# Four fused attention layers on eight cores: the per-engine orders of steps are rewritten

**Profile.** The page is one execution under the profiler, slowest core; times in us unless marked ns, Lnnn a source line. Parts: engine busy times, 40 slices in busy tenths (PEclk is TensorE's granted clock), DMA queues, the critical chain, the costliest instruction groups (busy, mean ns, idle before and its releaser), DMA issues.

```text
span 468.4 us, 5976 instructions; the slowest of 8 cores (460.3 to 468.4 us)
## 1 busy us (share of the span) xinstructions
PE 410.1 (88%) x2220; PEld 197.8 (42%) x2220; DVE 271.1 (58%) x530; ACT 177.5 (38%) x323; POOL 69.9 (15%) x91
## 2 busy tenths in 40 slices
...
GB/s 168 200 325 58 220 0 60 47 47 127 285 113 100 61 165 17 146 286 131 0 0 111 210 49 36 19 8 62 68 1 44 48 47 1 2 13 14 11 0 45
DMA packets 32257, 39.16 MB, mean 84 GB/s; under 512 B 4236, under 2 KB 22660, under 8 KB 32100
## 3 DMA queue, kind: packets, MB, share of 16 engines
...
## 4 chain that ended last, share of the span: by engine, by line
PE 69%; DVE 15%; ACT 5%; DMA 4%; issue 3%; SPq 2%; POOL 1%; DVEq 0%; ACTq 0%; POOLq 0%
PE PS L431 19%; PE PS L634 9%; PE PS L599 6%; PE PS L728 6%; PE PS L572 5%; DVE M L1062 4%; PE PS L650 4%; PE PS L693 2%; DVE JK L1056 2%; PE PS L604 2%; DVE P L1085 2%; ACT P L888 2%; PE PS L436 2%; PE PS L605 1%; DMA X<-in_x 1%
## 5 line engine op out<-in xcount | busy, mean ns | idle before, releaser
L888 ACT ACTIVATE P<-PS 128x512 f32<-128x512 f32 x168 | 94.0, 594 | 52.8 <-PE PS L599 32.6
L1062 DVE TENSOR_REDUCE M<-PS 128x2 f32<-128x1024 f32 x80 | 94.7, 1217 | 17.1 <-PE PS L572 14.0
L572 PE MATMUL PS<-K,Q 97*128 97x512 bf16 (+1 forms) x128 | 46.3, 470 | 17.7 <-DMA Q<-T 6.4
L634 PE MATMUL PS<-P,V 128*32 128x512 f32 (+1 forms) x448 | 54.1, 572 | 1.6 <-ACT P L888 1.6
L599 PE MATMUL PS<-Q,K 100*128 100x512 bf16 (+1 forms) x128 | 44.8, 400 | 2.0 <-ACT P L888 1.2
L1100 DVE RECIPROCAL SS<-PS 128x512 f32<-128x512 f32 (+1 forms) x8 | 20.5, 2556 | 19.7 <-PE PS L650 19.7
L1002 DVE SCALAR_TENSOR_TENSOR F<-PS,cols,T 128x256 f32<-128x256 f32 (+1 forms) x21 | 11.2, 533 | 35.5 <-ACT T L847 35.5
L572 PEld LDWEIGHTS PS<-K,Q 97*128 97x128 bf16 (+1 forms) x128 | 12.0, 109 | 44.3 <-DVE M L1062 18.1
L599 PEld LDWEIGHTS PS<-Q,K 100*128 100x128 bf16 (+1 forms) x128 | 11.2, 98 | 44.9 <-ACT P L888 34.4
L1056 DVE CUSTOM_DVE_ANT_0 JK<-PS,MK 128x256 f32<-128x256 f32 x64 | 27.1, 423 | 2.8 <-POOL MKT L1292 0.6
L862 ACT ACTIVATE MT<-PS 12x512 bf16<-12x512 f32 (+2 forms) x16 | 7.6, 475 | 55.4 <-PE PS L590 55.3
...
...
...
## 6 DMA issues: line engine op xcount, KB each, us to landing
...
```

What stands on the lines that cost most here:

```text
L572: x = e.matmul(PS[:, b, :], t.Q[0:rows_, hd, qt * 128:qt * 128 + 128], t.K[0:rows_, hd, :], start=True, stop=True)
L634: x = e.matmul(PS[32 * m:32 * m + 32, 6, 0:w], lhs, rhs, start=(j == 0), stop=(j == (1 if y == "2" else 3)), tile_position=(0, 32 * m), sk ...
L888: e.activation(to, x, ACT.Exp, scale=t.scale).then_inc(q.sem("act.exp", st), 1)
L1062: x = e.tensor_reduce(m[:, qt, 2 * h:2 * h + 2], PS[:, b0:b1 + 1, :], AX.X, ALU.max)
```

**Timings so far.**

- three executions: 500.22, 525.11 and 470.25 us
- the profiled execution, and its span on the slowest core: 470.25 us, 468.4 us
- spans of the eight cores: 460.3 to 468.4 us
- mean granted TensorE clock of the cores: 0.930 to 0.960
- busy on the slowest core: VectorE, ScalarE, GpSimd: 271.1, 177.5, 69.9 us
- `w_mlp_w1`, four DMAs of 1024 KB, issued from 113.16 us: 8.7 us from issue to landing (median)
- 0 to 24 us: TensorE busy, DMA share: 10.25 us, 0.81
- 262 to 285 us: TensorE busy, DMA share: 18.36 us, 0.27

**Task.**

```python
# layer 0: 16 heads of 16, 512 queries, 512 keys
attn = softmax(where(kv_mask, (q * scale) @ k, -inf))
mean, ex2 = attn @ v, attn @ (v * v)
x = (masked_instance_norm(x) * sqrt(relu(ex2 - mean * mean)) + mean) * mask
# layer 1: 16 heads of 32, 256 latent rows, 256 context rows + the latents as keys
o = softmax(masked(q @ kmat / DH)) @ v
o = rmsnorm(o @ out_w + out_b + latents, postnorm_w)
x = gelu(o @ mlp_w1 + mlp_b1) @ mlp_w2 + mlp_b2 + latents      # 512 -> 2048 -> 512
# layer 2: 32 query heads and 8 key heads of 16, an additive mask
x = layer_norm(softmax(q @ k * scale + mask) @ v @ Wo + bo + x)
# layer 3: 16 heads of 16, 512 queries, 512 keys, position codes, layer norms
r = softmax(Q @ K / 4) @ V @ Wo + layer_norm(x + pos)
x = gelu(layer_norm(r) @ W1 + b1) @ W2 + b2 + r
```

**Change tried.** The five lists of steps are replaced. They hold the same steps, and nothing else of the file is altered, so the operations and transfers are the same ones; which PSUM bank and which waits a step gets follow from the new lists. The diff is cut to the stretches that move most:

- GpSimd issues the loads of the transposed context, layer 1's key weights and the bias rows ahead of building the identity (`0.start`); before, they stood behind the first projections. SyncE issues `0.load` ahead of the columns, and the mask row ahead of the stacks.
- SyncE issues `1.w1` (the MLP's first weights) after `1.turn 3`, before ahead of `1.klat 0`.
- ScalarE: the load of the square-root table for layer 1 (`1.table 0`) stands in layer 0; `1.yt` stands ahead of the squares, and `1.bc` ahead of the Gelu table. In layer 2's end `3.bc` and `3.qp` stand ahead of the exponential table.
- TensorE runs all of `fc1` before `3.ktr`, `2.k` and `fc2`.
- GpSimd scales the masks of layer 2 (`2.mask`) ahead of `3.vones` and the biases, before between `2.q 0` and `2.q 1`.

```diff
     "pe": """
...
-        1.vals 3 1-2, 1.sums 3 0, 1.vals 3 3, 1.early 1 0, 1.f1 0 0, 1.f1 1 0, 1.yt 0 0, 1.yt 1 0, 2.k 0 0, 1.bc 0 0,
-        1.fc1 0 0, 1.fc1 1 0, 1.fc1 2 0, 1.fc1 3 0, 1.fc1 4 0, 1.fc1 5 0, 3.ktr 0 0, 3.ktr 1 0, 1.fc2 0 0, 1.fc1 6 0,
-        1.fc2 1 0, 1.fc1 7 0, 1.fc2 2 0, 1.fc2 3 0, 1.fc2 4 0, 3.proj 0 1, 1.fc2 5 0, 1.fc2 6 0, 1.fc2 7 0, 3.proj 1 1,
...
+        1.early 0 0, 1.vals 3 2, 1.sums 3 0, 1.vals 3 3, 1.early 1 0, 1.f1 0 0, 1.f1 1 0, 1.yt 0 0, 1.yt 1 0, 1.fc1 0 0,
+        1.fc1 1 0, 1.bc 0 0, 1.fc1 2 0, 1.fc1 3 0, 1.fc1 4 0, 1.fc1 5 0, 1.fc1 6 0, 1.fc1 7 0, 3.ktr 0 0, 3.ktr 1 0,
+        2.k 0 0, 1.fc2 0 0, 3.proj 0 1, 1.fc2 1 0, 1.fc2 2 0, 1.fc2 3 0, 1.fc2 4 0, 1.fc2 5 0, 1.fc2 6 0, 1.fc2 7 0,
...
     "act": """
-        0.start 0 0, 0.proj 0 0-1, 0.proj 1 0, 0.x 0 0, 0.proj 1 1, 0.turn 0 0, 1.kctx 0 0, 0.sc 0 0-9, 0.turn 1 0,
...
-        1.sc 1 5-7, 1.sc 2 0-3, 1.turn 3 0, 1.out 1 0, 1.sc 2 4-7, 1.sc 3 0-2, 1.out 2 0, 1.sc 3 3-7, 1.table 0 0,
-        1.out 3 0, 1.f1b 0 0, 1.f1b 1 0, 1.root 0 0, 1.table 1 0, 1.yt 0 0, 1.bc 0 0, 1.fc1 0 0, 3.ktr 0 0, 1.fc1 1 0,
...
-        3.qroot 0 0, 2.table 1 0, 3.bc 0 0, 3.qp 0 0, 3.qp 1 0, 3.turn 0 0, 3.sc 0 0-9, 3.turn 1 0, 3.sc 0 10-15,
...
+        0.start 0 0, 0.proj 0 0-1, 0.proj 1 0, 0.turn 0 0, 0.x 0 0, 0.proj 1 1, 1.kctx 0 0, 1.table 0 0, 0.sc 0 0-11,
...
+        1.sc 1 6-7, 1.sc 2 0-4, 1.out 1 0, 1.turn 3 0, 1.sc 2 5-7, 1.sc 3 0-1, 1.out 2 0, 1.sc 3 2-7, 1.out 3 0,
+        1.yt 0 0, 1.f1b 0 0, 1.f1b 1 0, 1.root 0 0, 1.bc 0 0, 1.table 1 0, 1.fc1 0 0, 1.fc1 1 0, 3.ktr 0 0, 3.ktr 1 0,
...
+        3.bc 0 0, 3.qp 0 0, 3.qp 1 0, 2.table 1 0, 3.turn 0 0, 3.sc 0 0-10, 3.turn 1 0, 3.sc 0 11-15, 3.sc 1 0-6,
...
     "pool": """
-        0.start 0 0, 0.proj 0 0-1, 0.rowsload 0 0, 0.proj 1 0, 1.load 0 0, 1.load 1 0, 1.kctx 0 0, 0.proj 1 1,
-        1.load 2 0, 0.v 0 0-1, 1.kctx 1 0, 1.kctx 2 0, 2.start 0 0, 1.kctx 3 0, 1.klat 0 0, 1.q 0 0, 1.lato 0 0,
-        1.klat 1 0, 1.q 1 0, 1.lato 1 0, 1.q 2 0, 1.klat 2 0, 1.klat 3 0, 1.fold 0 0, 1.q 3 0, 1.fold 0 1,
-        1.fold 1 0-1, 1.fold 2 0-1, 1.fold 3 0-1, 1.bias 0 0, 3.proj 0 1, 1.bias 1 0, 3.vones 0 0, 2.k 0 0, 2.bias 0 0,
-        3.proj 1 1, 2.q 0 0, 2.mask 0 0, 2.q 1 0, 2.bias 1 0, 2.q 2 0, 2.q 3 0, 3.pb 0 0, 3.qp 0 0, 3.qp 1 0""",
+        1.load 0 0, 0.rowsload 0 0, 0.start 0 0, 0.proj 0 0-1, 1.load 1 0, 0.proj 1 0, 1.kctx 0 0, 0.proj 1 1,
+        0.v 0 0-1, 1.kctx 1 0, 1.kctx 2 0, 1.kctx 3 0, 1.load 2 0, 1.klat 0 0, 1.q 0 0, 1.klat 1 0, 1.q 1 0, 1.q 2 0,
+        1.klat 2 0, 1.fold 0 0, 1.klat 3 0, 1.q 3 0, 1.fold 0 1, 1.fold 1 0-1, 1.fold 2 0-1, 1.fold 3 0-1, 1.lato 0 0,
+        1.lato 1 0, 3.proj 0 1, 2.k 0 0, 2.start 0 0, 2.mask 0 0, 3.vones 0 0, 1.bias 0 0, 1.bias 1 0, 2.bias 0 0,
+        3.proj 1 1, 2.q 0 0, 2.q 1 0, 2.q 2 0, 2.q 3 0, 2.bias 1 0, 3.pb 0 0, 3.qp 0 0, 3.qp 1 0""",
     "sp": """
-        0.start 0 0, 0.load 0 0, 0.ones 0 0, 0.proj 0 0-1, 0.mask 0 0, 0.proj 1 0, 0.turn 0 0, 0.proj 1 1, 0.turn 1 0,
-        0.turn 2 0, 1.onesk 0 0, 0.move 0 0, 1.kctx 0 0, 0.move 1 0, 0.turn 3 0, 1.kctx 1 0, 0.move 2 0, 1.kctx 2 0,
-        1.kctx 3 0, 1.onesq 0 0, 1.mask 0 0, 1.w1 0 0, 1.klat 0 0, 1.q 0 0, 1.klat 1 0, 1.q 1 0, 1.turn 0 0, 1.q 2 0,
-        1.klat 2 0, 1.klat 3 0, 1.turn 1 0, 1.q 3 0, 1.turn 2 0, 1.w2a 0 0, 1.turn 3 0, 2.w 0 0, 3.w 0 0, 2.mask 0 0,
...
+        0.load 0 0, 0.start 0 0, 0.ones 0 0, 1.onesk 0 0, 0.mask 0 0, 0.proj 0 0-1, 0.turn 0 0, 0.proj 1 0-1,
+        1.kctx 0 0, 0.turn 1 0, 0.turn 2 0, 0.move 0 0, 0.move 1 0, 0.turn 3 0, 1.kctx 1 0, 1.kctx 2 0, 1.kctx 3 0,
+        0.move 2 0, 1.onesq 0 0, 1.mask 0 0, 1.klat 0 0, 1.q 0 0, 1.klat 1 0, 1.q 1 0, 1.turn 0 0, 1.q 2 0, 1.klat 2 0,
+        1.turn 1 0, 1.klat 3 0, 1.q 3 0, 1.turn 2 0, 1.turn 3 0, 1.w1 0 0, 1.w2a 0 0, 3.onesk 0 0, 3.w 0 0, 1.w2b 0 0,
```

More of the change, by code:

```diff
@@ L17 @@
     "pe": """
[L18 to L32, removed]
@@ L33 @@
-        1.sc 1 4, 1.smax 3 0, 1.sc 1 5-6, 1.smax 3 1-2, 1.sc 1 7, 1.sc 2 0, 1.smax 3 3, 1.vals 1 0-1, 1.sc 2 1-2,
-        1.vals 1 2, 1.sc 2 3, 1.turn 3 0, 1.sc 2 4, 1.vals 1 3, 1.sums 1 0, 1.sc 2 5-6, 1.vals 2 0, 1.sc 2 7, 1.sc 3 0,
-        1.vals 2 1, 1.sc 3 1-2, 1.vals 2 2-3, 1.sc 3 3-4, 1.sums 2 0, 1.sc 3 5-6, 1.vals 3 0, 1.sc 3 7, 1.early 0 0,
-        1.vals 3 1-2, 1.sums 3 0, 1.vals 3 3, 1.early 1 0, 1.f1 0 0, 1.f1 1 0, 1.yt 0 0, 1.yt 1 0, 2.k 0 0, 1.bc 0 0,
-        1.fc1 0 0, 1.fc1 1 0, 1.fc1 2 0, 1.fc1 3 0, 1.fc1 4 0, 1.fc1 5 0, 3.ktr 0 0, 3.ktr 1 0, 1.fc2 0 0, 1.fc1 6 0,
@@ L58 @@
-    "act": """
-        0.start 0 0, 0.proj 0 0-1, 0.proj 1 0, 0.x 0 0, 0.proj 1 1, 0.turn 0 0, 1.kctx 0 0, 0.sc 0 0-9, 0.turn 1 0,
[L60 to L64, removed]
-        1.sc 1 5-7, 1.sc 2 0-3, 1.turn 3 0, 1.out 1 0, 1.sc 2 4-7, 1.sc 3 0-2, 1.out 2 0, 1.sc 3 3-7, 1.table 0 0,
-        1.out 3 0, 1.f1b 0 0, 1.f1b 1 0, 1.root 0 0, 1.table 1 0, 1.yt 0 0, 1.bc 0 0, 1.fc1 0 0, 3.ktr 0 0, 1.fc1 1 0,
[L67 to L70, removed]
-        3.qroot 0 0, 2.table 1 0, 3.bc 0 0, 3.qp 0 0, 3.qp 1 0, 3.turn 0 0, 3.sc 0 0-9, 3.turn 1 0, 3.sc 0 10-15,
[L72 to L75, removed]
@@ L76 @@
-    "dve": """
-        0.proj 0 0, 0.mask 0 0, 0.proj 0 1, 0.proj 1 0, 0.x 0 0, 0.smax 0 0-7, 0.v 0 0, 0.rows 0 0, 0.smax 1 0-1,
-        0.v 0 1, 0.smax 1 2-3, 1.kctx 0 0, 0.smax 1 4, 0.proj 1 1, 0.smax 1 5, 1.v 0 0, 0.smax 1 6-7, 0.rows 1 0,
-        0.smax 2 0-1, 0.x 0 1, 1.mask 0 0, 0.smax 2 2-4, 0.rec 0 0, 0.smax 2 5-7, 0.rows 2 0, 1.kctx 1 0, 0.norm 0 0,
-        0.smax 3 0-5, 0.rec 1 0, 0.smax 3 6, 0.norm 1 0, 0.smax 3 7, 0.rows 3 0, 1.kctx 2 0, 0.var 0 0, 0.f3 0 0,
-        0.rec 2 0, 0.norm 2 0, 1.kctx 3 0, 0.f4 0 0, 0.rec 3 0, 0.norm 3 0, 0.f3 1 0, 1.v 1 0, 0.f4 1 0, 1.klat 0 0,
-        1.q 0 0, 1.q 1 0, 1.v 2 0, 1.klat 1 0, 1.klat 2 0, 1.smax 0 0-3, 1.rows 0 0, 1.q 2 0, 1.klat 3 0, 1.v 3 0,
-        1.smax 1 0-3, 1.rows 1 0, 1.q 3 0, 1.smax 2 0-3, 1.rows 2 0, 1.rec 0 0, 1.smax 3 0-1, 1.norm 0 0, 1.smax 3 2-3,
-        1.rows 3 0, 1.rec 1 0, 1.norm 1 0, 1.rec 2 0, 1.norm 2 0, 1.rec 3 0, 1.norm 3 0, 1.f1 0 0, 1.f1 1 0, 1.eps 0 0,
-        1.yt 1 0, 1.rstd 0 0, 1.fc1 0 0, 1.fc1 1 0, 1.fc1 2 0, 3.k 0 0, 1.fc1 3 0, 3.krstd 0 0, 1.fc1 4 0, 3.knorm 0 0,
-        2.k 0 0, 1.fc1 5 0, 1.fc1 6 0, 1.fc1 7 0, 3.proj 0 1, 1.res 0 0, 1.res 1 0, 3.wb 0 0, 3.proj 1 1, 2.q 0 0,
-        2.q 1 0, 3.v 0 0-1, 2.smax 0 0-1, 2.q 2 0, 2.smax 0 2-3, 2.v 0 0, 2.smax 1 0, 2.rows 0 0, 2.smax 1 1, 2.q 3 0,
-        2.smax 1 2-3, 2.sc 0 1, 2.smax 2 0, 2.sc 0 2-3, 2.smax 2 1, 2.rows 1 0, 2.sc 0 5, 2.smax 2 2, 2.sc 0 6-7,
-        2.smax 2 3, 2.rows 2 0, 2.sc 1 1, 2.turned 0 0, 2.sc 1 2, 2.smax 3 0, 2.sc 1 3, 2.smax 3 1, 2.norm 0 0,
-        2.sc 1 5-6, 2.smax 3 2, 2.sc 1 7, 2.smax 3 3, 2.sc 2 1-3, 2.rows 3 0, 2.turned 1 0, 2.sc 2 5-6, 2.norm 1 0,
-        2.sc 2 7, 2.sc 3 1-3, 2.turned 2 0, 2.sc 3 5, 2.norm 2 0, 2.sc 3 6-7, 3.wc 0 0, 2.turned 3 0, 2.norm 3 0,
-        2.f1 0 0, 2.f2 0 0, 2.f1 1 0, 2.eps 0 0, 2.f2 1 0, 2.rstd 0 0, 2.f3 0 0, 2.f3 1 0, 3.q 0 0, 3.q 1 0,
-        3.qeps 0 0, 3.qrstd 0 0, 3.qp 0 0, 3.qp 1 0, 3.smax 0 0-7, 3.smax 1 0, 3.rows 0 0, 3.smax 1 1-7, 3.smax 2 0,
-        3.rows 1 0, 3.smax 2 1-7, 3.rows 2 0, 3.smax 3 0-4, 3.turned 0 0, 3.norm 0 0, 3.smax 3 5-7, 3.rows 3 0,
-        3.turned 1 0, 3.norm 1 0, 3.ql 0 0, 3.wb 1 0, 3.turned 2 0, 3.norm 2 0, 3.ql 1 0, 3.turned 3 0, 3.norm 3 0,
-        3.wc 1 0, 3.f1 0 0, 3.f1 1 0, 3.f3 0 0, 3.f3 1 0, 3.eps 0 0, 3.rstd 0 0, 3.f4 0 0, 3.f4 1 0, 3.f4 2 0,
-        3.f4 3 0, 3.f5 0 0, 3.f5 1 0""",
@@ L104 @@
-    "sp": """
-        0.start 0 0, 0.load 0 0, 0.ones 0 0, 0.proj 0 0-1, 0.mask 0 0, 0.proj 1 0, 0.turn 0 0, 0.proj 1 1, 0.turn 1 0,
-        0.turn 2 0, 1.onesk 0 0, 0.move 0 0, 1.kctx 0 0, 0.move 1 0, 0.turn 3 0, 1.kctx 1 0, 0.move 2 0, 1.kctx 2 0,
-        1.kctx 3 0, 1.onesq 0 0, 1.mask 0 0, 1.w1 0 0, 1.klat 0 0, 1.q 0 0, 1.klat 1 0, 1.q 1 0, 1.turn 0 0, 1.q 2 0,
-        1.klat 2 0, 1.klat 3 0, 1.turn 1 0, 1.q 3 0, 1.turn 2 0, 1.w2a 0 0, 1.turn 3 0, 2.w 0 0, 3.w 0 0, 2.mask 0 0,
-        1.w2b 0 0, 3.proj 0 1, 2.onesq 0 0, 2.k 0 0, 3.wf 0 0, 2.onesk 0 0, 3.proj 1 1, 2.q 0 0, 3.onesq 0 0, 2.q 1 0,
-        2.turn 0 0, 2.q 2 0, 2.turn 1 0, 2.q 3 0, 2.turn 2 0, 2.move 0 0, 2.rowsload 0 0, 2.turn 3 0, 3.onesk 0 0,
-        2.move 1 0, 3.post 0 0, 2.move 2 0, 3.qp 0 0, 3.turn 0 0, 3.qp 1 0, 3.turn 1 0, 3.turn 2 0, 3.move 0 0,
-        3.turn 3 0, 3.move 1 0, 3.move 2 0, 3.f5 0 0, 3.f5 1 0""",
+        0.proj 0 0-1, 0.proj 1 0-1, 0.smax 0 0-7, 0.smax 1 0, 0.v 0 0, 0.turn 0 0, 0.smax 1 1-2, 0.v 0 1, 0.sc 0 0,
@@ new lines @@
+        0.smax 1 3-4, 1.kctx 0 0, 0.smax 1 5-6, 1.v 0 0, 0.sc 0 1, 0.smax 1 7, 0.sc 0 2-6, 0.sums 0 0, 0.sc 0 7-8,
+        0.smax 2 0-1, 0.sc 0 9-10, 0.sums 0 1, 0.turn 1 0, 0.sc 0 11-12, 0.vals 0 0, 0.sc 0 13, 0.smax 2 2-3,
+        0.sc 0 14-15, 0.sums 0 2, 0.sc 1 0-1, 0.smax 2 4-5, 0.sums 0 3, 0.vals 0 1-3, 0.sc 1 2-3, 0.smax 2 6-7,
```

(17 more changed lines are left out.)

56 lines of the change are left out of this document (added).

**Estimate beforehand.** The prediction took the kernel to be bound by TensorE, busy 410.1 us of a span of 468.4. Its terms: 470 + 1.5 (opening) - 2 (MLP) - 1.5 (layer 2) - 1 (seam to layer 3) = 467 us, between 456 and 479.

**After the run.** New time over old: 1.0465, so slower.

The new lists make the kernel slower: the ratio of its time to the time before is 1.0465, with a 95% interval of 1.0416 to 1.0515. The profiled execution took 490.39 us (span 488.6 us on core 1) against 470.25 us. The forecast of 467 us, and its range up to 479, missed by over 20 us.

A forecast was written before the change was run, and what follows sets the result against it.

The forecast's parts named there:

- TensorE's work: Whole kernel: same steps and operands, so TensorE's busy time of 410.1 us stays; only the 58 us of idle can shrink.
- The opening: Start of the kernel: x and the context 2 to 3 us later, about 1 us given back; sum 1.5 us lost.
- the mask row's place ahead of the stacks: Opening: the mask row issued ahead of the stacks, with a quieter bus behind it, gives about 1 us back.
- The strongest counter-case: Early loads delay x, context and first stacks by 8 us, fc1 waits 4 more: 480 us; slower by over 2%: 0.15.
- Its other half: Start of the MLP: the late 4 MB of MLP weights make fc1 wait another 4 us.
- The seam behind layer 0: Between layers 0 and 1: counted among the remaining seams, said to change by a microsecond either way.
- The earlier start of the MLP: Start of the MLP: with YT first, fc1 begins about 2 us earlier; gain 2 us.
- The late loading of the first MLP weights: Start of the MLP: the first weights, issued at about 175 us, should land before fc1 begins.
- The earlier scaling of layer 2's masks: Layer 2: mask scalings on GpSimd hold VectorE's first maxima until 270.7 us; done earlier, they free about 1.5 us.
- The seam to layer 3: Between layers 2 and 3: counted in the sum as a gain of 1 us.
- three gains: Start of the MLP 2 us, layer 2's mask scalings 1.5 us, seam to layer 3 1 us.
- the one loss that was forecast: Opening of the kernel: 1.5 us lost.

**Why the prediction was wrong.**

**TensorE's work was expected to stay and the idle time to shrink a little.** The count of matmuls stayed, but the idle time grew from 58.3 to 71.8 us, and busy time rose by 6.7 us (410.1 to 416.8). The busy time rose where new idle stretches came and the granted clock fell: in the opening from 0.93 to 0.85, in the seam behind layer 0 from 1.00 to 0.78, in layer 1's attention from 1.00 to 0.95, where the same 440 matmuls took 61.84 us instead of 58.45. An added wait costs twice: 1.5 us of idle before a transposition was followed by windows of 4 us at a granted clock of 0.57 to 0.80. The prediction had no term for that.

**The opening was priced at 1.5 us lost; it lost 8.5 to 10, and this is the largest cause of the outcome.** The step that failed took the effect of 2.7 MB of early loads on the two big inputs alone ("x and the context 2 to 3 us later"), and counted the mask row's place ahead of the stacks as a gain of 1 us. The big inputs were hardly touched: on the slowest core the first product of x began at 6.25 us instead of 8.06 and that of the context at 12.50 instead of 11.60 (medians over the cores 7.2 instead of 8.2, and 12.8 instead of 11.7). What ends the opening is small: the columns of scales (27.5 KB), rows of ones, a mask row and stacks of 128 KB. Issued behind x, the context and the bulk, the columns landed 14 to 18 us after their issue on the eight cores instead of 2 to 3. The row of ones took 18.14 us, and SyncE's queue, in order, stood still for 10.6 us at the mask row that waits for it, with the stacks behind. The first row-maximum product began at a median over the cores of 34.5 us instead of 24.4; with the opening of both queues put back it began at 26.3, and the ratio fell from 1.0465 to 1.0248. Putting back GpSimd's part alone gave 30.4 us, SyncE's alone 31.3 us: either part leaves small transfers level with or behind bulk. The Trainium skill, "DMA: Bandwidth & Descriptors", section "Queues, rings and completion order", says that each DMA engine takes the queues that have work in turn, a packet at a time; by that a further bulk stream slows a small transfer in another queue, and the traces agree: with GpSimd's loads out of the way and SyncE's order kept, the row of ones took 12.53 us instead of 18.14 and the columns 8.6 instead of 14.1, on the same core. The strongest counter-case had named 8 us for the early loads, and the size came true, but not its path: it delayed x, the context and the stacks, and of these only the stacks were 8 us late. Its other half, a wait of 4 us for the MLP's weights, did not come. The mask row and the columns were not followed through SyncE's queue.

**The seam behind layer 0 was held to change by a microsecond either way; it grew by 5.1 us.** Two moves of the lists were overlooked. SyncE's move of unit 2's rows went behind two key stacks, and the loads of layer 1's query and output weights went from early in layer 0 to just beside that move. It landed at 125.5 us, 5 us after the sums that the last reciprocal also needs. With both moves put back the seam took 4.2 us on all eight cores instead of 9.9 to 11.9, and the ratio fell from 1.0465 to 1.0317; which of the two moves weighs more was not tried.

**Layer 1's attention had no term; it grew by 3.4 us on the median core and by 7.0 us on the slowest, which sets the time.** The new order brings GpSimd's sums of exponentials (2.34 us, two SBUF inputs) to just ahead of VectorE's splitting of the row maxima. The instructions hit took 2.17 and 2.36 us instead of 0.17. With nothing reordered and one wait added, which holds the sums until the maxima are split, the stage took 59.7 to 60.6 us on all cores, against 61.2 to 66.1 with the collisions and 59.0 to 59.1 before the change. A kernel with one more wait was faster in this stage. The Trainium skill, "SBUF — State Buffer", section "Who interferes with whom", says that VectorE and GpSimd share a pair of SBUF ports as an exclusive lock, and that whichever starts first blocks the other for its whole instruction. It counts among the VectorE operations that can be hit `tensor_scalar`, and `tensor_tensor` with both inputs in SBUF, and says that `tensor_reduce` never is. The traces agree in each: the two that were hit are such a TENSOR_SCALAR and such a TENSOR_TENSOR, and a TENSOR_REDUCE from PSUM that ran beside another sum of 2.34 us kept its 1.22 us.

**The earlier start of the MLP was priced at 2 us gained; it cost 0.8.** The first product of the MLP (`fc1`) did begin sooner, 2.1 us behind the start of the transposes of its input instead of 3.4. But before the change TensorE had filled that gap with 1.89 us of key projection for layer 2, and this work only moved behind `fc1`. What counts is the time in which TensorE has nothing to do, and that grew from 0.17 to 1.01 us, as `fc1` now waits for ScalarE's scaled input with nothing in between. The kernel before, then the one after:

```profile
200.31 0.92 PE L431 MATMUL PS<-YT,w_mlp_w 128*128 128x256 f32 x3 [0.17 <-ACT YT L934]
```

```profile
222.26 1.10 PE L427 MATMUL PS<-YT,w_mlp_w 128*128 128x256 f32 x4 [1.01 <-ACT YT L930]
```

From the start of those transposes to the end of the last MLP product the time on core 1 went from 61.4 us (196.87 to 258.26) to 62.2 us (220.15 to 282.36). The late loading of the first MLP weights cost nothing, as forecast: they were issued from 201.18 us and not at the assumed 175, and `fc1` still waited for ScalarE and not for a DMA.

**The earlier scaling of layer 2's masks was priced at 1.5 us gained; layer 2 began later instead.** The wait it removes is real (0.56 us of VectorE's idle time is put down to it before), but after the change another one ends later: SyncE issues three sets of rows of ones at the end of the MLP, ahead of the last key stacks, and ScalarE waits for those stacks before it can split the second query projection. The kernel before, then the one after:

```profile
266.25 0.48 ACT L847 ACTIVATE T<-PS,cols 128x256 bf16<-128x256 f32 x1 [1.26 <-DMA K<-T]
269.42 1.03 PE L582 MATMUL PS<-K,Q 96*128 96x256 bf16 x8
270.86 0.42 DVE L1056 CUSTOM_DVE_ANT_0 JK<-PS,MK 128x256 f32<-128x256 f32 x1 [0.56 <-POOL MKT L1292]
```

```profile
282.39 0.76 SPq L422 DMA_DIRECT2D Q<-onerow  x1
...
285.27 3.65 SPq L1362 DMA_DIRECT2D K<-T  x4
...
291.99 0.47 ACT L843 ACTIVATE T<-PS,cols 128x256 bf16<-128x256 f32 x1 [2.90 <-DMA K<-T]
294.97 1.04 PE L578 MATMUL PS<-K,Q 96*128 96x256 bf16 x8
```

The first row-maximum product of layer 2 came 12.6 us after the last MLP product (which ended at 282.4 us) instead of 11.2 (258.3 us) on core 1, and 12.6 instead of 11.9 at the median of the cores. No run put these rows of ones back, so their part is read from the traces and not shown by an experiment.

**The seam to layer 3 was priced at 1 us gained; it grew too.** From the last value product of layer 2 to layer 3's first product it is 30.1 us instead of 28.7 on core 1, and 30.1 instead of 29.3 at the median. The 3.1 us that the kernel gained behind layer 1's attention came from stages that the forecast held nearly constant: layer 2's attention (59.9 to 61.6 us over the cores, 60.3 to 66.8 before) and the stretch from layer 3's first product to TensorE's last (95.5 to 98.7 us, 97.5 to 100.2 before). What in the new order brings this was not tried.

**Together.** With the opening, the seam and the held sums put right and all else of the new order kept, the kernel took 473.90 to 476.88 us, a ratio of 1.0092 with an interval of 1.0017 to 1.0168. Those three are most of the loss of 4.65%. The rest lies in a longer layer 0 (its attention took 91.6 to 93.4 us against 87.5 to 88.9 before) and in an opening that still ended at 28.1 us instead of 24.4 (medians), and its cause stays open. Where three gains were forecast, each of the stretches concerned got about 1 us longer, and the one loss that was forecast was too small by a factor of about six.
